# A batch aggregate in PSUM, a third copy on VectorE, and an adjacency matrix made by GpSimd

### What does this kernel compute?

```python
h = relu(layernorm(x)); x = x + L0(h, adj)   # mean over neighbours, two projections
h = relu(layernorm(x)); x = x + L1(h, adj)   # graph attention, 4 heads
h = relu(layernorm(x)); x = x + L2(h, adj)   # learned adjacency, see below
h = relu(layernorm(x)); x = x + L3(h, adj)   # self attention under the mask

def L0(x, adj):
    a = (adj != 0).astype(x.dtype)
    deg = sum(a, axis=1)
    msum = einsum('bij,bif->bjf', a, x)
    mean = msum / maximum(deg, 1.0)[..., None]
    return relu(x @ W_upd + mean @ W_msg + bias)

def L2(x, A):
    D = abs(x[:, :, None, :] - x[:, None, :, :])        # all pairs of nodes
    h = einsum('bijc,oc->bijo', D, W1) + b1             # 64 channels
    m, v = mean and variance of h over batches and pairs
    h = leaky((h - m) / sqrt(v + EPS) * g1 + be1)
    s = where(A > 0, einsum('bijo,uo->biju', h, W2) + b2, NEG)
    y = softmax(s) @ x @ Wg.T + bg                      # then a norm over the batch, leaky
    return concat([x, y]) @ Wt.T + bt
```

### Which lines change?

`AGG` moves from the SBUF tile `PT` to free columns of PSUM bank 7, behind the node values `XB` that VectorE's subtractions read. The lanes that VectorE copies out are those of steps 1, 6 and 11 in place of 1 and 9; ScalarE copies 10 a graph in place of 11. In the front sweep `A01` is made by GpSimd at the head of its iteration (`(adj == 0) == 0`) in place of VectorE near the end of its own; the load of the next adjacency into the same slot now also waits for the mask.

```diff
-COPY_ON_DVE = (1, 9)
+COPY_ON_DVE = (1, 6, 11)
...
-        AGG = PT[:, 0, 4 * B:4 * B + 3]
...
         XB = PS[1][:, 0:N]
+        AGG = PS[1][:, N:N + 3]
...
                 wait(sp, a01_ready, used)
+                wait(sp, mask_made, used)
...
             for n in range(B + 10):
+                if has(n):
+
+                    pool.wait_ge(adj_loaded[n % 2], (n // 2 + 1) * 16)
+                    wait(pool, agg0, n - 1)
+                    pool.tensor_scalar(A01[:, n % 2, :], AJ[:, n % 2, :], 0.0, 0.0, ALU.is_equal, ALU.is_equal).then_inc(a01_ready, 1)
...
-                if has(n):
-                    wait(dve, agg0, n - 1)
-                    dve.tensor_scalar(A01[:, u, :], AJ[:, u, :], 0.0, None, ALU.not_equal).then_inc(a01_ready, 1)
```

### What did one profiled run look like?

The page is one execution under the profiler, slowest core; times in us unless marked ns, Lnnn a source line. Parts: engine busy times, 40 slices in busy tenths (PEclk is TensorE's granted clock), DMA queues, the critical chain, the costliest instruction groups (busy, mean ns, idle before and its releaser), DMA issues.

```text
span 2757.0 us, 51765 instructions
## 1 busy us (share of the span) xinstructions
PE 2127.2 (77%) x15816; PEld 961.7 (35%) x15816; DVE 2484.9 (90%) x3824; ACT 2282.8 (83%) x2613; POOL 1515.3 (55%) x1194
## 2 busy tenths in 40 slices
PE   3777777667777777777777777768999898999577
PEld 3666665212211122221122211123444444444366
DVE  5999998699999999999999999988889998999566
ACT  2777776779999999999999999977888888888366
POOL 4566665879889889888888988911111110110000
PEclk8999998889999999999999999989999999999689
DMA  3000000334444444443444444478899999998301
GB/s 98 26 29 29 29 27 13 161 137 168 169 167 175 166 164 170 163 174 160 174 168 165 175 163 167 167 280 319 314 326 325 329 330 321 328 325 296 130 23 38
DMA packets 156320, 488.28 MB, mean 177 GB/s; under 512 B 18528, under 2 KB 44192, under 8 KB 155872
## 3 DMA queue, kind: packets, MB, share of 16 engines
q1 hardware_dynamic: 148976, 474.02, 45.7%
q0 software_dynamic: 4688, 12.83, 1.3%
q10 hardware_dynamic: 2592, 0.66, 0.1%
HBM read 252.32 MB, written 235.13 MB: 177 GB/s over the span
## 4 chain that ended last, share of the span: by engine, by line
ACT 29%; issue 23%; PE 18%; DVE 18%; DMA 8%; ACTq 1%; POOL 1%; DVEq 1%
ACT ARENA L730 13%; ACT YG L741 7%; PE PSUM L1063 5%; PE PSUM L1006 5%; DVE SM L1379 4%; DMA STATS<-skew 4%; ACT YG L730 4%; DMA skew<-HT 4%; DVE ARENA L1228 3%; PE PSUM L1022 3%; ACT ARENA L753 2%; DVE YG L1287 2%; PE PSUM L1128 1%; DVE mx L1242 1%; ACT YG L769 1%
## 5 line engine op out<-in xcount | busy, mean ns | idle before, releaser
L583 POOL TENSOR_TENSOR ARENA<-HT 128x2048 f32<-128x2048 f32 x256 | 921.7, 3628 | 84.0 <-PE PSUM L1022 83.9
L1022 PE MATMUL PSUM<-ARENA,W1T 128*64 128x512 f32 x3072 | 750.0, 620 | 267.9 <-ACT YG L741 260.2
L730 ACT ACTIVATE ARENA<-ARENA 128x2048 f32<-128x2048 f32 x384 | 729.7, 1934 | 69.3 <-DVE ARENA L1366 62.9
L1379 DVE BATCH_NORM_STATS2 SM<-PSUM 128x6 f32<-128x512 f32 x1024 | 648.5, 684 | 53.2 <-PE PSUM L1022 47.5
L1022 PEld LDWEIGHTS PSUM<-ARENA,W1T 128*64 128x64 f32 x3072 | 194.2, 138 | 805.3 <-issue 677.5
L741 ACT ACTIVATE YG<-PSUM 128x1024 f32<-128x1024 f32 x352 | 365.5, 1038 | 1.9 <-DVE SM L1379 1.7
L1022 PE MATMUL PSUM<-YG,W1T 128*64 128x512 f32 x1024 | 250.7, 616 | 62.5 <-ACT YG L741 62.5
L1366 DVE TENSOR_TENSOR ARENA<-HT,PSUM 128x2048 f32<-128x2048 f32 x128 | 290.9, 2272 | 0.0
L583 POOL TENSOR_TENSOR YG<-HT 128x2048 f32<-128x2048 f32 x64 | 231.7, 3620 | 62.4 <-PE PSUM L1022 60.5
L605 POOL DMA_DIRECT2D skew<-HT x32 | 17.9, 559 | 428.7 <-ACT HT L801 428.7
L730 ACT ACTIVATE YG<-YG 128x2048 f32<-128x2048 f32 x128 | 245.0, 1922 | 0.0
(11 more groups left out here) (257 smaller groups left out, 4089.4 us busy)
## 6 DMA issues: line engine op xcount, KB each, us to landing
kept<-YG SPq DMA_DIRECT2D x416, 512.0 KB, 2.6
MN<-kept SPq DMA_DIRECT2D x224, 512.0 KB, 5.8
ARENA<-kept SPq DMA_DIRECT2D x192, 512.0 KB, 6.0
ARENA<-in_adj_dram SPq DMA_DIRECT2D x32, 256.0 KB, 2.7
STATS<-skew POOLq DMA_DIRECT2D x32, 256.0 KB, 6.5
resid<-YG SPq DMA_DIRECT2D x32, 128.0 KB, 1.7
masks<-MN SPq DMA_DIRECT2D x1, 4096.0 KB, 11.2
H<-masks SPq DMA_DIRECT2D x32, 128.0 KB, 4.9
```

The costliest lines, as they stand in the source:

```text
L583: pool.tensor_tensor(pairs(PD[k % RING]), ahead(b, k), here(b, k), ALU.subtract).then_inc(diff_pool, 1)
L730: act.activation(PD[k % RING], PD[k % RING], ACT.Abs).then_inc(abs_a, 1)
L1022: ins = pe.matmul(lane(phase, k)[half * MID:(half + 1) * MID, c * 512:(c + 1) * 512], W1T[:, :], split[:, 2 * c:2 * c + 2, half, :], start ...
L1379: ins = dve.bn_stats(BNS[:, k * 12 + i * 6:k * 12 + i * 6 + 6], lane(phase, k)[:, i * 512:(i + 1) * 512])
```

### How fast was the old version?

| | before |
|---|---|
| time, median of 3 runs (lowest to highest) | 2758.29 us (2753.2 to 2763.97) |
| the profiled execution: time, span | 2758.79 us, 2757.0 us |
| busy over the span: PE, DVE, ACT, POOL | 2127.2, 2484.9, 2282.8, 1515.3 us |
| first pair sweep, one graph: from one L1358 to the next | 1000.88 to 1041.51 us |
| 1000 to 1200 us: L741 ACT copy of a lane, mean | 1039 ns |
| 1000 to 1200 us: L1384 DVE copy of a lane (128x1024), mean | 1206 ns |
| 1000 to 1200 us: L1358 DVE copy SBUF to PSUM (128x256), mean | 408 ns |
| 1000 to 1200 us: L1391 DVE aggregate, mean | 1011 ns |
| 200 to 400 us: L563 POOL copy (128x256), mean | 396 ns |

### What was predicted before the run?

The prediction took ScalarE's 38.1 us a batch to bound the pair sweep and VectorE to be full in the front sweep. Sum: 2758 − 67 (pair sweep) − 5 (front sweep) = 2686 us, 8 times in 10 between 2664 and 2718.

### Did it help?

New time over old: 0.9654, so faster.

| | before | after |
|---|---|---|
| time, median | 2757.54 us | 2662.42 us (2660.57 to 2664.95, 4 runs) |
| ratio of after to before, 95% interval | | 0.9654, 0.9633 to 0.9675 |
| profiled execution, span | 2757.0 us | 2661.3 us |
| busy over the span: PE, DVE, ACT, POOL | 2127.2, 2484.9, 2282.8, 1515.3 us | 2093.0, 2419.3, 2246.6, 1569.6 us |

What follows compares the result with a forecast made beforehand.

Steps and rivals of the forecast that it cites:

- the gain per batch: Pair sweep: a batch falls from 40.63 to 38.5 us, 2.1 us saved, times 32 batches: 67 us.
- the front sweep: Front sweep: the adjacency leaves full VectorE for GpSimd's idle time; 0.3 us times 32, about 9, taken as 5 us.
- The main cause: Pair sweep: the two-number copy holds VectorE 2.75 us until GpSimd's subtraction ends; from PSUM some 0.1 us.
- ScalarE as the new limit: Pair sweep: ScalarE loses one copy, 0.9 us, from 39.0 to 38.1 us a batch, and becomes the bound; VectorE 37.8.
- A few tenths of coupling left: Pair sweep: some waiting stays above ScalarE's 38.1 us, so a batch was taken as 38.5 us.

### Why was the prediction right in direction and wrong in size?

The time fell from 2757.5 to 2662.4 us, ratio 0.9654 (0.9633 to 0.9675); forecast were 2686 us, and 2664 to 2718 as the range. The mechanism in the pair sweep was right; what failed are three terms of the sum: the gain per batch (2.1 us forecast, 2.72 measured), the longer wait at the first graph (left out, some 12 us) and the front sweep (5 us of gain forecast, 2.6 us lost in the profile).

**The main cause was named rightly.** The copy that saves a batch's mean and variance, two numbers from SBUF to SBUF, occupied VectorE for 2.75 us a batch, because it waited for GpSimd's subtractions. With the aggregate moved to PSUM and nothing else changed it takes 147 ns and the kernel takes 2686.7 us where the one before takes 2754.7: 68 of the 95 us. With the aggregate left in SBUF and two copies of one number the kernel takes 2684.8 us; PSUM is one way to rid the copy of its wait, not the only one. The last graph's copy, with GpSimd idle, took 0.17 us in the kernel before.

**ScalarE as the new limit: right.** The prediction took ScalarE's idle time behind that copy (1.60 us) and one copy of a lane (0.9 us) as the gain and put the limit at 38.1 us a batch. After the change ScalarE is busy 200.00 us in 200, and a batch takes 37.91 us. The third lane that VectorE copies in place of ScalarE gives 0.92 us a batch once VectorE has been freed of the wait; with that as the only change a batch gains 0.53 us, VectorE is busy 196.89 us in 200, and the kernel takes 2740.5 us, a ratio of 0.9945.

**"A few tenths of coupling left", 2.1 us saved a batch: mis-sized, 2.72.** The prediction kept 0.4 us of waiting for which no row spoke; ScalarE has none left, and its limit, counted from start to start (16 absolute values of 1.80 us and 10 copies of 0.90), is 37.8 and not 38.1, against 37.91 us measured for the batch. That is 0.6 us times 32, some 19 us.

**The first graph's copy: missing from the sum.** The prediction took one steady batch for all 32. When the first graph's mean and variance were saved, in the second batch, GpSimd ran several subtractions without a gap, and the same copy waited 16.20 us, with ScalarE idle for 14.98. The first two batches together became 17.2 us shorter, about 12 more than twice 2.72.

**The front sweep, 5 us less: wrong in sign.** GpSimd's pass over 512 integers was estimated at 0.8 us and takes 1.94. It still fits into the 2.14 us in which GpSimd was idle, so the steady iterations are a little shorter (four take 52.85 us, they took 53.22; 0.09 us each, not 0.3; where the instruction stood, VectorE now waits some 0.15 us for its own preceding result). But in the first iterations the matrix comes late in GpSimd's order of work, TensorE waits 6.37 us for that of one graph where it waited 2.54, and the sweep ends later: VectorE's update of x runs 5.1 us late by the fifth graph and 2.4 by the last. GpSimd's adjacency alone makes the kernel slower, ratio 1.0017 (1.0002 to 1.0032).

Together the misses are 19 and 12 us of gain too little forecast in the pair sweep, and about 8 too much in the front (5 forecast, 2.6 lost): some 23 of the 24 us between 2686 and 2662.

### What carries over to other kernels?

Look for tiny instructions with long records: a copy of two numbers that takes 2.75 us is a wait, and a copy of one number at a time, or a source in PSUM, took it away (0.14 and 0.15 us). Look at the first batches as well as at a steady one: the wait for GpSimd's gap was 16.20 us there. Moving work from one engine to another paid in full only after the engine that receives it had been freed: the same third copy gave 0.53 us a batch before and 0.92 after.

### What did the runs show of the hardware that was not expected?

VectorE's copy of two float32 numbers from SBUF to SBUF waited for a gap in GpSimd's work and not for the end of one instruction (16.20 us over four of its ends), while copies of one number ran in 0.14 us beside the same work. Not every pass of VectorE from SBUF to SBUF is held up so. In the kernel before, the adjacency pass over 512 integers took its usual 0.42 us inside an instruction of GpSimd, as the profile has it; which other pairs of instructions exclude each other stays open.

```profile
38.74 3.03 POOL L530 TENSOR_TENSOR SM<-SM,small 128x16 f32<-128x16 f32 x1 [2.26 <-DVE SM L1202]
...
40.49 0.42 DVE L1342 TENSOR_SCALAR ARENA<-ARENA 128x512 f32<-128x512 int32 x1
```

ScalarE's records grew without its work growing. The groups of the kernel after from 1000 to 1200 us (L736 is the absolute value, L747 the copy of a lane):

```profile
L736 ACT ACTIVATE ARENA<-ARENA 128x2048 f32<-128x2048 f32 x65 | 157.3, 2741 | 0.0
...
L747 ACT ACTIVATE YG<-PSUM 128x1024 f32<-128x1024 f32 x53 | 97.9, 1848 | 0.0
```

The means were 1935 and 1039 ns before, and a batch nevertheless got shorter; from start to start the absolute value takes 1.80 us in both kernels. Records of one engine overlap here (157.3, 97.9 and the 45.5 us of the same operation on `YG` sum to more than 200), so the price of an instruction is read here from the spacing of the starts. That ScalarE is never idle does not explain it: with the aggregate in PSUM as the only change it was just as full (200.00 of 200), and the means were 1987 and 1085 ns. The cause stays open.

TensorE's granted clock in the pair sweep went from 0.96 to 1.00. Before, it idled 2.56 us in each batch behind ScalarE's late step, and the eight matmuls that followed took 2.5 to 3.6 us where the others take 1.94; the longest of these times are near what the lower of its two levels, 1.2 GHz, would give against the upper, 2.4 GHz.

```profile
1019.78 3.56 PE L1022 MATMUL PSUM<-ARENA,W1T 128*64 128x512 f32 x8 [2.56 <-ACT YG L741]
```

With that wait gone the granted clock stays at the upper level: it is 1.00 in the three kernels whose ScalarE has no idle time there, and 0.97 and 0.98 with the third copy alone and with GpSimd's adjacency alone, where the wait stayed.
